# Router logits as transposed wide products, one softmax for four token tiles, and the bias rows, the keys and the bank load in another order

## The chip, the cores and the metric

The kernel runs on the 8 cores of one Trainium2 chip. Each core has one sequence half: four batches of 1024 tokens, 512 tokens a core. The cores do not talk to each other; each core holds what it needs of the half before its own. The metric is device microseconds of the slowest core, the median of several executions.

## What is computed

The reference is a two-layer decoder. Layer 0 is an attention with a delta rule and a router, a cross attention with a relative position bias, and a quantised feed-forward; layer 1 is an attention over a bank of 2048 keys, a second cross attention and a spline feed-forward; a layer norm follows each. The change lies in the end of the first attention, where a router mixes four outputs per head:

```python
h1 = jax.nn.silu(router_feat @ r_w1 + r_b1)
logits = (h1 @ r_w2 + r_b2).reshape(B, L, H, 4)
p = jax.nn.softmax(logits, -1)        # then kept away from 0 by a floor of 0.01
# the four outputs of each head, weighted by p, are summed, RMS-normed and sent through Wo
# x = layernorm(x + that)
```

`r_w1` is 312 x 624, `r_w2` 624 x 16 (4 heads, 4 outputs). Behind it, the cross attention needs keys and values of a context of 77 tokens (`xattn_wk`, `xattn_wv`) and a bias looked up by the distance of query and key.

## The kernel before

The program is a row of blocks. In a block each engine has its own list of instructions, written out by hand, with semaphores between engines; at a block's end all five engines meet before the next block begins. The block of this change is `route` (line 1348), with `with nc.Block()` at line 1402; the cross attention follows in the next block (line 2495), whose SP list begins with the late loads (line 2498). All DMAs are issued by SP, in the order of its list.

The 512 tokens of a core are four tiles of 128 (`NB`). The router's 624 hidden units are five chunks of at most 125 (`RC`, `RM`). Lists in `route`, as far as the change touches them:

- **SP** (1404 to 1422): the norm and head loads, then 21 `rest_loads` for later blocks, then the bank keys (`bv`, 2 MB, line 1412). Then it waits until ScalarE has copied the bias rows (`b_c`), stores them to DRAM (`biasrow`, 1415), waits for the store to land, and issues 16 loads that read them back shifted, one per pair of heads and near tile (1422).
- **TensorE** (1425 to 1512): turns the features (1428) and the context (1433); five hidden products of 512 tokens each (1439), on top of what an earlier block put into the banks; the sum of the ternary weights (1442); the logits, for each half and each tile five products with the hidden units as stationary and `rw2`, 16 columns, as moving operand (1449), so tokens land on partitions; the bias rows (1455) and the far bias (1456); `join` per tile (1464: weighted outputs are transposed and added), `sums` (1473), `scales` (1483), `attn_out` (1490); last the keys and values of the context (1511). The order of the tail is join 0, 1, 2, sums(0), join 3, scales(0), sums(1), attn_out(0), scales(1), attn_out(1), keys.
- **ScalarE**: Silu per chunk (1525), the Exp table, Exp per half (1530), the bias copies (1535, 1536), Sign of the second ternary weight (1538), square and copy of each joined tile (1543, 1544), the masked key copies (1551), Sign of the first ternary weight (1553).
- **VectorE**: ternary sums (1573, 1574), norm weights (1581 to 1584), the two lifts of the ternary weights (1587), then the softmax in two halves of two tiles, woven with the weighing of the outputs (`weigh`, 1608), then `mix_scale`, `scale_mix`, the residual (1647) and the layer norm (1649, run by the helper of line 262).

Waits are `wait_ge` on the engine's own list: a waiting instruction holds all behind it on its engine. `do(..., lag=n)` makes an engine wait for its own instruction n back.

Of the kernel before, what the change touches and what calls it, by code (L numbers as in the profile page):

```python
# [23 lines left out]
P = 128  # L24
# [100 lines left out]
def decoder(nc, A, out):  # L125
    ctx = ExitStack()
    with ctx:
# [1220 lines left out]
        def route(retired):  # L1348
# [4 lines left out]
            with st:  # L1353
# [6 lines left out]
                h1 = tb("h1", [RM, RC, G])  # L1360
                lg = tb("lg", [P, NB * H, NOUT])
# [27 lines left out]
                r1, r1c, r2, lr, ex = (lsem(n) for n in ("router_h", "router_h_silu", "logits", "logits_less_max", "logits_exp"))  # L1389
# [12 lines left out]
                with nc.Block() as block:  # L1402
                    @block.sync
                    def _(sp):
# [7 lines left out]
                        load(sp, bv[:, :, :], chunks(A["L1_attn_k"]), gram_in)  # L1412

# [4 lines left out]
                        for b in range(NEAR):  # L1418
                            for h in range(0, XH, 2):
                                slot = (h % 8) // 2 * 4 + h // 8 * 2  # L1420
                                src = biasrow[h:h + 1, b * P:b * P + 1]
                                sp.dma_start(bias[:, b, slot:slot + 2, :], bass.AP(src.tensor, src.offset, [[1, P], [BROW, 2], [1, MEM]])).then_inc(bias_in, 16)

                    @block.tensor
                    def _(pe):
# [14 lines left out]
                        pe.wait_ge(c_tc, 1)  # L1440
                        pe.wait_ge(ws_p, 1)
                        pe.matmul(PS[:, 5, 480:482], ones[:, :], wsum[:, :], start=True, stop=True).then_inc(ws_r, 1)

                        for half in range(2):
                            for b in tiles_of(half):
                                for m_ in range(RC):
                                    w = min(RM, RH - m_ * RM)
                                    pe.wait_ge(r1c, m_ + 1)
                                    m = pe.matmul(PS[:, 6 + half, b * 16:(b + 1) * 16], h1[0:w, m_, b * P:(b + 1) * P], rw2[0:w, m_, :], start=m_ == 0, stop=m_ == RC - 1)
                            m.then_inc(r2, 1)  # L1450
# [5 lines left out]
                        pe.matmul(PS[:, 4, 2 * P:2 * P + XH], onehot[:, BROW - P:BROW], relb[:, :], start=True, stop=True).then_inc(b_p, 1)  # L1456

# [48 lines left out]
                        pe.wait_ge(ws_t, 1)  # L1506
                        for kind in range(2):
                            for o in range(ND):
                                at = (ND * (1 + kind) + o) * MEM
                                for c in range(ND):  # L1510
                                    m = pe.matmul(PS[:, 5, at:at + MEM], xwkv[:, c, kind * D + o * P:kind * D + (o + 1) * P], cT[:, c, :], start=c == 0, stop=c == ND - 1)
                        m.then_inc(k_p, 1)

                    @block.scalar
                    def _(act):
# [11 lines left out]
                        for half in range(2):  # L1527
                            act.wait_ge(lr, half + 1)
                            v = lg[:, half * NB // 2 * H:(half + 1) * NB // 2 * H, :]
                            do(act.activation(v, v, ACT.Exp), ex, lag=1)  # L1530
# [6 lines left out]
                        act.wait_ge(lift_r, 1)  # L1537
                        do(act.activation(f2[:, :, :].rearrange("p c n -> p (c n)"), w2f, ACT.Sign, bias=lift[:, 0:1]), lag=1)
# [7 lines left out]
                        act.wait_ge(k_p, 1)  # L1546
                        act.wait_ge(xz, 2)
                        for c in range(ND):
                            at = (ND + c) * MEM
                            for j in range(2):  # L1550
                                do(act.activation(xk[:, c, j, 0:MEM], PS[:, 5, at:at + MEM], ACT.Copy, scale=headmask[:, j:j + 1]), xk_c, lag=1)
# [12 lines left out]
                    def _(dve):  # L1564
# [21 lines left out]
                        for n, wf in enumerate((w2f, w1f)):  # L1586
# [3 lines left out]
                        HB = NB // 2  # L1590
                        lgs = [lg[:, k * HB * H:(k + 1) * HB * H, :] for k in range(2)]
                        lms = [lm[:, k * HB * H:(k + 1) * HB * H] for k in range(2)]

                        def softmax(k, ready):

                            dve.wait_ge(r2, k + 1)
                            yield do(dve.tensor_tensor(lgs[k].rearrange("p (b h) i -> p b (h i)", b=HB), PS[:, 6 + k, k * HB * 16:(k + 1) * HB * 16].rearrange("p (b n) -> p b n", b=HB), rows(rb2[:, :], HB), ALU.add), lag=ready)
                            yield do(dve.tensor_reduce(lms[k], lgs[k], X, ALU.max), lag=ready)
# [1141 lines left out]
```

## Time and profile before

| | us |
|---|---|
| median of 2 runs | 482.36 (480.79 to 483.94) |
| profiled execution | 483.72 |
| its span, slowest core (core 1) | 481.9 |
| spans of the other cores | 474.3 to 477.3 |
| busy on core 1: PE / DVE / ScalarE | 406.7 / 313.3 / 216.9 |
| mean granted PE clock, core 1 | 0.911 |

A span goes from the first to the last instruction of a core; the profiled time holds the launch around it too. PE is TensorE's matmul, DVE is VectorE, ACT is ScalarE, POOL is GpSimd, SP the engine that issues DMAs. PE's busy time has the matmuls' modelled ends in it and overlaps. The granted clock is 1.00 at 2.4 GHz and 0.50 at 1.2 GHz. Times in rows are microseconds from the span's start.

### The profile page before, as it was taken

To read this page: it belongs to the slowest core of one execution; us is meant where nothing else is said; L and a number is where in the kernel's file an instruction comes from. 1 tells how busy PE (TensorE), PEld (TensorE's weight loads), DVE (VectorE), ACT (ScalarE), POOL (GpSimd) and SP (SyncE) were. 2 spreads that over 40 slices of the span, in tenths; PEclk is the share of its full clock that TensorE was granted. 3 is DMA by queue.
4 is the path that set the end of the run, shared out by engine and by line. 5 is a ranking of instruction groups with operands and counts; after the bars stand their busy time and mean duration, and the time that the engine had idled before them with its cause. 6 is when DMAs were issued, how large, how long until landed. Compare 5 with 4: busy or idle time off the path is not lost.

```text
span 481.9 us, 6806 instructions; the slowest of 8 cores (474.3 to 481.9 us)
## 1 busy us (share of the span) xinstructions
PE 406.7 (84%) x2231; PEld 310.5 (64%) x2231; DVE 313.3 (65%) x855; ACT 216.9 (45%) x602; POOL 69.5 (14%) x88
## 2 busy tenths in 40 slices
PE   8997998879889998288997888899999987995940
PEld 3555547879776488255785377578888877883520
DVE  1797867848997794536678987474504325586757
ACT  1596247665634441243784753121223385961200
POOL 8940204511038200001010000000000000002000
PEclk9998999989999959779799999999999797997575
DMA  7630000000031146670000405000000000000001
GB/s 201 161 105 1 1 0 1 1 3 1 1 111 64 31 122 165 112 210 1 2 0 1 175 1 175 1 1 1 0 0 1 0 2 1 2 0 0 2 0 44
DMA packets 22852, 20.52 MB, mean 43 GB/s; under 512 B 10523, under 2 KB 21304, under 8 KB 22304
## 3 DMA queue, kind: packets, MB, share of 16 engines
q1 hardware_dynamic: 22656, 20.04, 15.2%
q8 instruction: 18, 0.29, 0.2%
q0 software_dynamic: 160, 0.04, 0.2%
q14 instruction: 18, 0.15, 0.1%
HBM read 19.51 MB, written 0.56 MB: 42 GB/s over the span
## 4 chain that ended last, share of the span: by engine, by line
PE 34%; DVE 14%; ACT 6%; issue 3%; ACTq 0%; DVEq 0%
PE PS L2193 6%; PE PS L2200 6%; PE PS L1721 5%; PE PS L1703 3%; PE PS L2281 2%; PE PS L2157 2%; ACT sc L1731 2%; PE PS L2658 2%; DVE sc L1767 1%; PE PS L2273 1%; PE PS L304 1%; PE PS L1834 1%; PE PS L1712 1%; PE PS L1996 1%; PE PS L2171 1%
## 5 line engine op out<-in xcount | busy, mean ns | idle before, releaser
L2193 PE MATMUL PS<-bias,bk 128*128 128x256 f32 x128 | 32.8, 381 | 1.5 <-ACT bias L310 1.5
L2200 PE MATMUL PS<-bv,xvw 128*128 128x256 f32 x128 | 32.5, 379 | 0.0
L2234 ACT ACTIVATE xvw<-PS 128x256 f32<-128x256 f32 x32 | 12.3, 385 | 40.8 <-PE PS L2193 40.7
L1731 ACT ACTIVATE sc<-PS,minus_max,rq 128x78 f32<-128x78 f32 x64 | 25.9, 437 | 5.4 <-DVE minus_max L1760 5.3
L2550 POOL TENSOR_TENSOR resid<-xa,bet 128x512 f32<-128x512 f32 x2 | 2.5, 1266 | 176.7 <-DVE xa L262 176.7
L2193 PEld LDWEIGHTS PS<-bias,bk 128*128 128x128 f32 x128 | 24.0, 190 | 5.1 <-ACT bias L310 2.0
L2200 PEld LDWEIGHTS PS<-bv,xvw 128*128 128x128 f32 x128 | 24.3, 190 | 3.4
L1721 PE MATMUL PS<-xvw,pT 128*128 128x256 f32 x80 | 20.2, 407 | 0.2 <-ACT pT L1739 0.2
L1721 PE MATMUL PS<-O,pT 128*128 128x256 f32 x80 | 18.8, 387 | 0.2 <-ACT pT L1739 0.2
L1170 DVE SCALAR_TENSOR_TENSOR branch<-ywq,midw,branch 128x512 f32<-128x512 f32 x24 | 18.7, 778 | 0.3
L310 ACT ACTIVATE xT<-PS 128x512 f32<-128x512 f32 x8 | 4.8, 598 | 29.7 <-PE PS L304 29.7
L505 DVE SCALAR_TENSOR_TENSOR acckv<-rawkv,convw,acckv 128x512 f32<-128x512 f32 x24 | 18.0, 823 | 0.0
L1721 PEld LDWEIGHTS PS<-xvw,pT 128*128 128x128 f32 x80 | 15.8, 204 | 3.4 <-issue 1.2
L1703 PE MATMUL PS<-O,hidden 128*128 128x160 f32 x64 | 15.0, 406 | 3.2 <-ACT spare L1734 2.3
L1721 PEld LDWEIGHTS PS<-O,pT 128*128 128x128 f32 x80 | 15.3, 196 | 2.3 <-issue 0.4
L2281 PE MATMUL PS<-xT,ywq 128*128 128x256 f32 x64 | 15.3, 387 | 1.5 <-ACT xT L310 1.5
L1703 PEld LDWEIGHTS PS<-O,hidden 128*128 128x128 f32 x64 | 13.6, 272 | 4.0 <-ACT spare L1734 2.9
L304 PE MATMUL PS<-ident,xa 128*128 128x128 f32 x24 | 4.9, 350 | 13.0 <-PEq L1402 8.5
L2243 DVE TENSOR_TENSOR xb<-xa,PS 128x512 f32<-128x512 f32 x2 | 1.4, 688 | 21.8 <-PE PS L2200 21.8
L1731 ACT ACTIVATE sc<-sc,minus_max 128x77 f32<-128x77 f32 x32 | 11.1, 349 | 9.4 <-DVE minus_max L1753 9.4
L1712 PE MATMUL PS<-ident,sc 128*128 128x128 f32 x80 | 11.6, 286 | 3.6 <-DVE sc L1767 3.6
L1739 ACT ACTIVATE pT<-PS 128x512 f32<-128x512 f32 (+1 forms) x24 | 11.2, 526 | 7.6 <-PE PS L1712 7.4
(491 smaller groups left out, 1052.9 us busy)
## 6 DMA issues: line engine op xcount, KB each, us to landing
bk<-in_L_xattn_Wkv SPq DMA_DIRECT2D x1, 2048.0 KB
bv<-in_L_attn_k SPq DMA_DIRECT2D x1, 2048.0 KB, 14.8
bk<-in_L_attn_kT SPq DMA_DIRECT2D x1, 2048.0 KB, 8.0
bv<-in_L_attn_v SPq DMA_DIRECT2D x1, 2048.0 KB, 8.3
bias<-biasrow SPq DMA_DIRECT2D x16, 77.0 KB, 3.8
ywq<-in_L_ffn_w1T SPq DMA_DIRECT2D x1, 1024.0 KB, 6.2
ywo<-in_L_ffn_w2T SPq DMA_DIRECT2D x1, 1024.0 KB, 9.6
ywq<-in_L_xattn_Wq SPq DMA_DIRECT2D x1, 1024.0 KB, 7.9
```

What stands on the lines that cost most here:

```text
L304: m = pe.transpose(PS[:, self.banks[half], (c * HALF + i) * P:(c * HALF + i + 1) * P], self.src[:, b, c * P:(c + 1) * P], ident[:, :])
L505: do(dve.scalar_tensor_tensor(acc_of(o, own), raw_of(o, own, k), convw[:, o, k:k + 1], acc_of(o, own), ALU.mult, ALU.add), convd if k == K ...
L1170: do(dve.scalar_tensor_tensor(dst, v, by, dst, ALU.mult, ALU.add), br_r if job == len(taps) - 1 else None, lag=0 if same else 1)
L1703: m = pe.matmul(PS[:, bank, first * KP:(first + 2) * KP], lhs, rhs, start=True, stop=True)
L1712: m = pe.transpose(PS[:, 4 + n, k % 4 * P:(k % 4 + 1) * P], sc[:, b % 2, :, :].rearrange("p h m -> p (h m)")[:, k * P:(k + 1) * P], ident[ ...
L1721: m = pe.matmul(PS[:, 7, 0:D], pT[:, k, :], self.valued[:, k, :], start=k == 0, stop=k == KC - 1)
L1731: do(act.activation(sc[:, b % 2, s, 0:self.keys], src, ACT.Exp, bias=nm[:, b % 2, s:s + 1], scale=1.0 if self.rq is None else self.rq[:, b ...
L1739: do(act.activation(pT[:, ks[0]:ks[-1] + 1, :].rearrange("p k i -> p (k i)"), PS[:, 4 + n, 0:len(ks) * P], ACT.Copy), self.copied, lag=1)
L2193: m = pe.matmul(PS[:, 4 + k % 2, 0:W], bk[:, c, n * P:(n + 1) * P], xsT[:, c, half * W:(half + 1) * W], start=c == 0, stop=c == ND - 1)
L2200: m = pe.matmul(PS[:, 6 * half + i, 0:D], gl[:, k % 3, i * P:(i + 1) * P], bv[:, n, :], start=n == 0, stop=n == BC - 1)
L2234: do(act.activation(gl[:, k % 3, :], PS[:, 4 + k % 2, 0:W], ACT.Gelu), b_g)
L2281: m = pe.matmul(PS[:, base + 1 + j % 3, o % 2 * W:(o % 2 + 1) * W], ywq[:, c, o * P:(o + 1) * P], xT[:, c, half * W:(half + 1) * W], start ...
```

## The change

The logits are made transposed: `rw2` is stationary and the hidden units move, 512 tokens at a time, so that the 16 logits land on 16 partitions; each chunk's product stands two chunks behind its hidden product. VectorE copies the result out of PSUM, TensorE turns it back in four transposes, and one softmax runs on all four tiles before the four weighings. The keys' products and their copies move to the front, beside the bias rows; the lifts and the first Sign move behind the weighings and the mix copies; SP's bank load moves behind the bias loads.

```diff
# SP
-                        load(sp, bv[:, :, :], chunks(A["L1_attn_k"]), gram_in)
                         sp.wait_ge(b_c, 3)
                         sp.dma_start(biasrow[:, :], browsb[:, :]).then_inc(b_out, 16)
                         sp.wait_ge(b_out, 16)
...
+                        load(sp, bv[:, :, :], chunks(A["L1_attn_k"]), gram_in)
# TensorE
-                        for m_ in range(RC):
-                            pe.wait_ge(ftc, 1)
-                            pe.matmul(PS[0:w, R1_BANKS[m_], :], rw1f[...], fT[:, :], ...).then_inc(r1, 1)
-                        (weight sum)
-                        for half in range(2):
-                            for b in tiles_of(half):
-                                for m_ in range(RC):
-                                    pe.wait_ge(r1c, m_ + 1)
-                                    m = pe.matmul(PS[:, 6 + half, b * 16:(b + 1) * 16], h1[0:w, m_, b * P:(b + 1) * P], rw2[0:w, m_, :], ...)
-                            m.then_inc(r2, 1)
+                        def hidden_chunk(m_):
+                            pe.matmul(PS[0:w, R1_BANKS[m_], :], rw1f[...], fT[:, :], ...).then_inc(r1, 1)
+                        def logits_of(m_):
+                            pe.wait_ge(r1c, m_ + 1)
+                            m = pe.matmul(PS[0:H * NOUT, 6, :], rw2[0:w, m_, :], h1[0:w, m_, :], start=m_ == 0, stop=m_ == RC - 1)
+                            if m_ == RC - 1:
+                                m.then_inc(r2, 1)
+                        pe.wait_ge(ftc, 1)
+                        hidden_chunk(0)
+                        hidden_chunk(1)
+                        for m_ in range(2, RC):
+                            hidden_chunk(m_)
+                            logits_of(m_ - 2)
+                            if m_ == 3:
+                                (weight sum)
+                        logits_of(RC - 2)
+                        logits_of(RC - 1)
+                        pe.wait_ge(r2c, 1)
+                        for b in range(NB):
+                            m = pe.transpose(PS[:, 7, b * 16:(b + 1) * 16], lT[:, b * P:(b + 1) * P], ident[0:H * NOUT, 0:H * NOUT])
+                        m.then_inc(r2t, 1)
                         (bias rows, far bias)
+                        pe.wait_ge(ws_t, 1)
+                        (keys' products, moved here from behind attn_out(1))
                         def scales(half):
-                            pe.wait_ge(lr, 2)
# ScalarE
-                        for half in range(2):
-                            act.wait_ge(lr, half + 1)
-                            do(act.activation(v, v, ACT.Exp), ex, lag=1)
+                        act.wait_ge(lr, 1)
+                        do(act.activation(lg[:, :, :], lg[:, :, :], ACT.Exp), ex, lag=1)
                         (bias copies)
-                        act.wait_ge(lift_r, 1)
-                        (Sign of f2)
+                        act.wait_ge(k_p, 1)
+                        (four key copies, moved here)
                         (square and copy of the joined tiles)
+                        act.wait_ge(lift_r, 1)
+                        (Sign of f2)
# VectorE
+                        dve.wait_ge(r2, 1)
+                        do(dve.tensor_copy(lT[:, :], PS[0:H * NOUT, 6, :]), r2c)
+                        dve.wait_ge(r2t, 1)
+                        (add of the second bias, max, subtract, wait for Exp, sum, reciprocal, scale, floor: all tiles at once)
+                        for b in range(NB):
+                            (weigh tile b)
                         for n, wf in enumerate((w2f, w1f)):
                             do(dve.tensor_scalar(wf, wf, wsc[:, 1 - n:2 - n], ROUND, ALU.mult, ALU.add), lift_r, lag=1)
-                        (softmax in two halves, woven with weigh(0) to weigh(3))
```

## Rows read from the trace of the kernel before

**Rows 1.** View of cores: span, and mean granted PE clock.
```profile
core 1: 481.9 us, clock 0.911
...
core 4: 474.7 us, clock 0.924
```
**Rows 2.** Timeline, SP of core 1: start, duration, queue, line, DMA, count.
```profile
180.38 0.43 SPq L205 DMA_DIRECT2D bv<-in_L_attn_k  x1
180.86 8.71 SPq L1415 DMA_DIRECT2D biasrow<-browsb  x1
195.40 8.31 SPq L1422 DMA_DIRECT2D bias<-biasrow  x16
204.08 0.37 SPq L205 DMA_DIRECT2D ywq<-in_L_xattn_Wq  x1
```
**Rows 3.** Timeline, PE of core 1 (idle time before in brackets).
```profile
162.93 4.55 PE L1439 MATMUL PS<-fT,rw1f 56*125 56x512 f32 x10
...
167.65 5.76 PE L1449 MATMUL PS<-rw,h 125*128 125x16 f32 x40
173.35 2.14 PE L1455 MATMUL PS<-onehot,relb 32*16 32x512 f32 x4
...
175.95 8.07 PE L1464 MATMUL PS<-ident,wO 128*128 128x128 f32 x48
183.86 0.95 PE L1473 MATMUL PS<-msw,mixsq 128*128 128x4 f32 x8
...
193.70 1.91 PE L1511 MATMUL PS<-cT,xwkv 128*128 128x77 f32 x16
...
263.31 2.72 PE L2658 MATMUL PS<-ywo,yv 128*128 128x256 f32 x18
```
**Rows 4.** Timeline, DVE of core 1.
```profile
171.29 1.28 DVE L1587 TENSOR_SCALAR ywq<-ywq,wsc 128x2048 f32<-128x2048 f32 x1
...
172.92 0.19 DVE L1599 TENSOR_TENSOR lg<-lg,lm 128x32 f32<-128x32 f32 x1
...
174.44 1.23 DVE L1608 TENSOR_TENSOR wO<-O,lg 128x1024 f32<-128x1024 f32 x1
...
178.28 2.36 DVE L1608 TENSOR_TENSOR wO<-O,lg 128x1024 f32<-128x1024 f32 x2
...
197.20 1.38 DVE L262 TENSOR_SCALAR xa<-xb,mv,rstd 128x256 f32<-128x256 f32 x4
...
218.56 0.69 DVE L1878 COPY xvw<-PS 128x512 f32<-128x512 f32 x1 [3.12 <-PE PS L2658]
```
**Rows 5.** Timeline, ScalarE of core 1, its last work in the block.
```profile
196.54 2.02 ACT L1553 ACTIVATE xwkv<-ywq,lift 128x2048 bf16<-128x2048 f32 x1
```
**Rows 6.** Timelines of core 4: SP's store and bias loads, DVE's last norm step.
```profile
180.95 4.60 SPq L1415 DMA_DIRECT2D biasrow<-browsb  x1
191.45 8.34 SPq L1422 DMA_DIRECT2D bias<-biasrow  x16
...
196.89 1.38 DVE L262 TENSOR_SCALAR xa<-xb,mv,rstd 128x256 f32<-128x256 f32 x4
```
**Rows 7.** Timeline, DVE of core 5: first instruction of the next block.
```profile
196.46 0.23 DVE L2556 CAST identb<-ident 128x128 bf16<-128x128 f32 x1 [0.54 <-PEq L1402]
```
**Rows 8.** Stretches, core 1: length, busy time per engine (instructions), PE clock, DMA.
```profile
161.00:168.00 7.00, 6.56 (x25) 3.19 (x24) 4.81 (x7) 4.16 (x8) 0.96 (x1) 1.00 0.26 53
168.00:172.00 4.00, 4.00 (x34) 4.00 (x33) 3.63 (x11) 1.75 (x3) 0.20 (x1) 0.86 0.53 124
172.00:176.00 4.00, 4.00 (x14) 2.27 (x14) 3.32 (x11) 0.23 (x1) 0.00 (x0) 0.50 0.71 207
176.00:180.00 4.00, 4.00 (x20) 4.00 (x20) 3.80 (x8) 3.03 (x6) 0.00 (x0) 0.50 0.20 27
180.00:184.00 4.00, 4.00 (x34) 4.00 (x33) 0.64 (x1) 1.15 (x4) 0.00 (x0) 0.86 0.28 48
```
**Rows 9.** DMA issues, 120 to 206 us: KB each, us from issue to landing.
```profile
bias<-biasrow SPq DMA_DIRECT2D x16, 77.0 KB, 3.8
```

More of the change, by code:

```diff
@@ new lines, in _ @@
+                        pe.wait_ge(ftc, 1)
[5 more added lines that the diff above has]
+                            if m_ == 3:
+                                pe.wait_ge(c_tc, 1)
+                                pe.wait_ge(ws_p, 1)
+                                pe.matmul(PS[:, 5, 480:482], ones[:, :], wsum[:, :], start=True, stop=True).then_inc(ws_r, 1)
@@ L1504, in _ @@
                         attn_out(1)
[L1506 to L1512, printed above, removed]
                     @block.scalar
@@ L1536, in _ @@
                         do(act.activation(far[:, :].rearrange("p (q a r) -> p a q r", q=4, a=2), PS[:, 4, 2 * P:2 * P + XH].rearrange("p (a q r) -> p a q r", a=2, q=4), ACT.Copy), b_c, lag=1)
-                        act.wait_ge(lift_r, 1)
-                        do(act.activation(f2[:, :, :].rearrange("p c n -> p (c n)"), w2f, ACT.Sign, bias=lift[:, 0:1]), lag=1)
+                        act.wait_ge(k_p, 1)
+                        act.wait_ge(xz, 2)
+                        for c in range(ND):
+                            at = (ND + c) * MEM
+                            for j in range(2):
+                                do(act.activation(xk[:, c, j, 0:MEM], PS[:, 5, at:at + MEM], ACT.Copy, scale=headmask[:, j:j + 1]), xk_c, lag=1)
                         for b in range(NB):
@@ L1544, in _ @@
                             do(act.activation(mixT[:, :, b * P:(b + 1) * P], PS[:, b, 0:D].rearrange("p (c i) -> p c i", c=ND), ACT.Copy), mt_c, lag=1)
[L1546 to L1551, printed above, removed]
+                        act.wait_ge(lift_r, 1)
+                        do(act.activation(f2[:, :, :].rearrange("p c n -> p (c n)"), w2f, ACT.Sign, bias=lift[:, 0:1]), lag=1)
                         act.wait_ge(lift_r, 2)
@@ L1591, in _ @@
[L1591 to L1598, printed above, removed]
-                            yield do(dve.tensor_tensor(lgs[k], lgs[k], bc(lms[k], NOUT), ALU.subtract), lr, lag=ready)
-                            dve.wait_ge(ex, k + 1)
-                            do(dve.tensor_reduce(lms[k], lgs[k], X, ALU.add))
-                            do(dve.reciprocal(lms[k], lms[k]))
-                            do(dve.tensor_tensor(lgs[k], lgs[k], bc(lms[k], NOUT), ALU.mult))
-                            yield do(dve.tensor_scalar(lgs[k], lgs[k], 1.0 - 4.0 * 0.01, 0.01, ALU.mult, ALU.add))
@@ L1606, in weigh @@
-                        def weigh(b):
-                            p = lg[:, b * H:(b + 1) * H, :].rearrange("p h i -> p i h")
-                            do(dve.tensor_tensor(wO[b].rearrange("p (i h d) -> p i h d", i=NOUT, h=H), O4[:, b, :, :].rearrange("p i (h d) -> p i h d", h=H), bc(p, DH), ALU.mult), wgh, lag=1)
-                        first, second = softmax(0, 0), softmax(1, 0)
-                        for _ in range(4):
-                            next(first)
-                        weigh(0)
```

34 lines of the change are left out of this document (19 added, 15 removed).

## The prediction, made before the change was run

> **What bounds it now.** I read the view of cores first. The program ends with its slowest core, core 1, whose span is several microseconds above that of core 4 [rows 1]. The profiled execution took 483.72 us, 1.82 us more than that span, and the two runs shown have a median of 482.36 us. So I make the sum against 483.72 and take 1.36 us off at the end.
>
> All engines meet between two blocks, and the change lies in the block before the meeting at 204.1. So I asked each engine's timeline what it does last there. SP is last on core 1 [rows 2]. It reaches the bank keys' load at 180.38, then the store of the bias rows, whose issue alone takes 8.71 us behind that 2 MB load. It waits for the store to land and then issues 16 bias loads from 195.40 to 203.71. The next block's first DMA starts at 204.08. PE's last are the key products, to 195.61 [rows 3], DVE ends at 198.58 [rows 4], ScalarE at 198.56 [rows 5]. The 5.5 us before the meeting belong to SP alone. On core 4 the same queue ends at 199.79 and its DVE at 198.27 [rows 6], so there SP costs 1.5 us; on core 5 DVE itself is last, and 0.54 us pass between its end and its next instruction [rows 7]. What SP costs thus differs by core, and the slowest core has the whole of it.
>
> Behind SP the second bound is a chain through PE and DVE: hidden products, logits, softmax, weighing, three joins, sums, mix scale, attention out, norm. PE is busy in all of 168 to 184, but its granted clock is 1.00 up to 168, falls in 168 to 172, is 0.50 from 172 to 180 and comes back in 180 to 184 [rows 8]. It fell after the narrow logits (16 moving columns) had begun. The three joins and the first sums stand in that stretch, 7.91 us from 175.95 to 183.86 [rows 3]. 20 join instructions in 4.00 us at 0.50 are 0.20 us each; at 1.00 half of it, and the 48 would take 4.8 us.
>
> **SP's queue.** The change moves one DMA, the bank load, behind the store and 16 bias loads. SP is at that place at 180.38, and it is not the bias copies that hold it: the bias products end at 176.1 at the latest (below), with their three copies right behind. Store: its issue costs between 0.43 us, as the bank load's there, and 8.71 us as now. I take 0.5, because what it stood behind is gone. Landing: now 14.5 us from issue to the next DMA; the bias loads take 3.8 us to land [rows 9], and I take that, being of like size and behind like traffic. So 180.4 + 0.5 + 3.8 = 184.7, and 16 loads of 8.31 us end at 193.0. The bank load follows; the load that follows those 16 today (204.08) took 0.37 us, so SP ends at 193.4. This is hidden under DVE, whose end I get at 197.5; cover is 4 us. Late next: the bank keys land some 13 us later, and the next block's loads queue behind them. The first product that needs those loads is at 263.31 [rows 3], the bank keys are read after it, so this costs nothing unless it exceeds tens of us.
>
> **PE and DVE, step by step.** The five hidden products take 4.55 us, 0.91 each [rows 3]. Removed: 40 instructions of narrow logits, 167.65 to 173.35. Added: five logits products of 512 moving columns. They aren't in the trace; the bounds are 0.91 us each at full clock, as the hidden ones, and 1.82 at half. I take 0.91, because the hidden products are nearest (same moving columns, same stream) and ran at 1.00. Ten products from 162.93 end at 172.0, with the weight-sum product between them at 172.1. Silu keeps pace, two chunks ahead.
>
> Then a round trip that wasn't there: DVE copies 16 x 512 (a 512-column copy from PSUM takes 0.69 us [rows 4]), PE turns it in four transposes (the 16 key instructions take 1.91 us, 0.12 each [rows 3]; with the wait for the last I take 0.6), and the add, max and subtract on twice the columns are three small DVE steps of 0.19 us and their gaps, 0.7. Logits less maximum are ready at 172.1 + 0.7 + 0.6 + 0.8 = 174.2, against 173.11 today. From there to the first weighing 1.33 us pass today (Exp and four DVE steps); the doubled columns add little, so it starts at 175.5. Four weighings of 1.23, then 1.16 each, end at 176.75, 177.9, 179.1 and 180.2. Today the first ends at 175.67 and the last at 180.64: one softmax costs the first tile 1.1 us and gives the last 0.4.
>
> The two lifts of the ternary weights (1.28 us each) move from before the softmax to behind the weighings, 180.2 to 182.7 on DVE; the next DVE step waits for the sums, which I get at 183.6, so they are hidden by 0.9 us. Their Sign on ScalarE moves behind the mix copies and has until the end of the block; without that cover each costs 2.0 us.
>
> On PE the bias products (2.6 us today at 0.50, half of it at full clock) and the key products (1.91 us) fill the wait for the first weighing: 173.5 + 1.3 + 1.9 = 176.7 at full clock, which I take, since logits precede them at 1.00; wholly at half clock it is 173.5 + 2.6 + 3.8 = 179.9, and the meeting moves by up to 3.1 us, to 201.1 (479.4 us). The key products leave the end of PE's list, where nothing waited for them.
>
> Joins begin at 176.75 instead of 175.95, and end 4.8 us later, 181.55, if the clock stays at full. But between the last logits product and the first join PE waits for the copy and runs narrow and short products, as it did when it fell; so I put half clock over 2 us of the joins, 1 us more: sums begin at 182.7 instead of 183.86. Bounds: 181.55, and 184.66 if the joins take today's 7.91. All behind it keeps its order, so DVE ends 1.1 us earlier, at 197.5; with the 0.54 of core 5 the next block begins at 198.0.
>
> **Sum.** 204.08 - 198.0 = 6.1 us; 483.72 - 6.1 = 477.6, less 1.36 is 476.3 us. Another core can now be the last, its later stages being as long; I say 477.0, own range 475 to 479.5.
>
> At one place the Trainium skill says otherwise. PE was busy 4.00 us of 4.00 from 172 to 176 and again from 176 to 180, with 0.50 granted [rows 8]. The Trainium skill, "TensorE: Matmul & The Clock Gate", section "What's actually happening", holds that the monitor sets the clock by how busy PE has recently been; by that the clock would not have fallen here, and the trace disagrees. By the rule the new block keeps full clock as well, which is the first rival below.
>
> **Rivals.**
> *Clock never falls (475.1).* Wide products, bias and keys keep PE at 1.00; joins end at 181.55, 1.15 us earlier than I take. For it: 161 to 168 at 1.00 with wide products. Against: the gap of the round trip and the bias products, which ran wholly at 0.50.
>
> *Clock falls earlier (483.0, slower than before).* The place is the interleaved run of hidden and logits products: the bias products, which also have 16 outputs, ran only at 0.50 and did not bring the clock back; if the logits with their 16 outputs let it go too, it falls at about 168, as now. Four products are left then, 3.6 us become 7.3, so logits end near 175.8; the turns (1.2), bias (2.6) and keys (1.9 to 3.8) follow at half clock, and joins start near 182.5, 6.5 us later than now. They take 4.8 to 7.9 us: sums at 187.3 to 190.4, 3.4 to 6.5 us later. The meeting then lies at 198.58 + 0.54 + 3.4 to 6.5 = 202.5 to 205.6, and the time between 480.8 and 483.9; I take 483.0. From 5.0 us on, it eats all that SP gives. Speaking for it: nothing in the trace shows a 16-output product at full clock. Against: the fall follows narrow, not wide products.
>
> *SP stays last (482).* If the store waits for the traffic ahead of it, not for the bank load, 180.4 + 14.5 + 8.3 + 0.4 = 203.6, and the meeting stays at 204. For it: the row loads just ahead are large too. Against: the store issues in 4.60 us on core 4 [rows 6] and 8.71 on core 1, with the same small loads ahead, so its time follows the bank load's traffic.
>
> **How the numbers follow.** My forecast 0.50, clock never falls 0.08, clock falls earlier 0.28, SP stays last 0.10, none of them 0.04. 474 to 484.5 holds about 8 in 10: it takes in both clock cases and the SP one, and leaves out the scatter of the runs (3.15 us between two) at its ends. About 2% is what a measurement of this kernel can tell from no change. All four cases lie within 2% of 482.36 (472.7 to 492.0). Faster than that needs all gains and a luckier clock in later stages: 0.05. Slower needs the early fall and a longer half-clock stretch behind it: 0.03. That leaves 0.92.
>
> **What would show it.** SP's bias loads end near 193, the bank load is its last issue, and the next block begins some 0.5 us after DVE's last norm step. Granted clock 1.00 up to 172, the wide logits 0.9 us each, joins begin near 176.8 (in core 1's times) and take about 6 us. Wide logits of 1.7 us or more, and joins beginning after 181, would be the early fall; bias loads ending after 198 would be the SP case. I am wrong in sign if DVE's norm ends later than 203.5 on the slowest core.

## The result, and the profile after

The median is now 479.12 us against 481.26 us for the kernel before in the same comparison: ratio 0.995, 95% interval [0.994, 0.996]. That is 2.1 us, within 2%. The forecast was 477.0, 5.4 us below the 482.36 shown then. In part of the runs told of below, one or both dies ran the program at a lower granted clock (a core at 0.77 to 0.89 on average, where others have 0.91 to 0.94); the ratios leave these times out, and a kernel that has no other time is read on its undisturbed cores alone.

The profiled execution took 479.11 us. In the view of cores the slowest is core 1 again, 4.6 us shorter than in [rows 1], and core 4 is 1.8 us longer:

```profile
core 1: 477.3 us, clock 0.921
...
core 4: 476.5 us, clock 0.930
```

SP of core 1 (timeline: start, duration, queue, line, DMA, count) answers to [rows 2]:

```profile
179.43 0.42 SPq L1414 DMA_DIRECT2D biasrow<-browsb  x1
183.20 8.31 SPq L1421 DMA_DIRECT2D bias<-biasrow  x16
191.56 1.44 SPq L205 DMA_DIRECT2D bv<-in_L_attn_k  x1
199.07 0.37 SPq L205 DMA_DIRECT2D ywq<-in_L_xattn_Wq  x1
```

The store's issue takes 0.42 us instead of 8.71, the loads begin 3.8 us after it instead of 14.5, and SP is done at 193.00. Then it waits 6 us for the others. PE of core 1, for [rows 3]:

```profile
162.23 2.84 PE L1439 MATMUL PS<-fT,rw1f 56*125 56x512 f32 x6
165.00 1.03 PE L1444 MATMUL PS<-h,rw 125*16 125x512 f32 x2
165.96 1.12 PE L1439 MATMUL PS<-fT,rw1f 56*125 56x512 f32 x2
167.01 1.03 PE L1444 MATMUL PS<-h,rw 125*16 125x512 f32 x2
...
169.33 2.75 PE L1444 MATMUL PS<-h,rw 125*16 125x512 f32 x6
172.93 0.41 PE L1463 MATMUL PS<-ident,lT 16*128 16x16 f32 x4 [0.84 <-DVE lT L1598]
173.27 1.16 PE L1469 MATMUL PS<-onehot,relb 32*16 32x512 f32 x4
...
174.68 2.01 PE L1477 MATMUL PS<-cT,xwkv 128*128 128x77 f32 x16
176.95 7.06 PE L1486 MATMUL PS<-ident,wO 128*128 128x128 f32 x48 [0.26 <-DVE wO L1611]
183.85 0.95 PE L1495 MATMUL PS<-msw,mixsq 128*128 128x4 f32 x8
```

The logits run at full rate: six instructions, which are three products, in 2.75 us. The 0.84 in brackets is PE's wait for the copy that turns them round, the 0.26 the wait for the first weighing. DVE of core 1, for [rows 4, 7]:

```profile
172.19 0.68 DVE L1598 COPY lT<-PS 16x512 f32<-16x512 f32 x1 [1.45 <-PE PS L1444]
...
173.96 0.23 DVE L1602 TENSOR_TENSOR lg<-lg,lm 128x64 f32<-128x64 f32 x1
...
175.67 4.63 DVE L1611 TENSOR_TENSOR wO<-O,lg 128x1024 f32<-128x1024 f32 x4
...
184.91 0.17 DVE L1621 TENSOR_SCALAR ms<-PS 128x8 f32<-128x8 f32 x1 [2.21 <-PE PS L1495]
...
197.18 1.38 DVE L262 TENSOR_SCALAR xa<-xb,mv,rstd 128x256 f32<-128x256 f32 x4
199.10 0.23 DVE L2550 CAST identb<-ident 128x128 bf16<-128x128 f32 x1 [0.54 <-PEq L1403]
```

DVE is now last in the block, at 198.56, and the next block begins 0.54 us later. The 2.21 us before L1621 say that DVE itself waits for PE's sums. The same stretches as in [rows 8] (length; busy time of PE, weight load, DVE, ScalarE and GpSimd; PE clock; DMA):

```profile
161.00:168.00 7.00, 6.87 (x21) 2.26 (x19) 4.72 (x6) 3.61 (x7) 1.16 (x1) 1.00 0.30 53
168.00:172.00 4.00, 4.00 (x11) 1.05 (x10) 1.81 (x9) 2.18 (x3) 0.00 (x0) 1.00 0.50 125
172.00:176.00 4.00, 3.16 (x23) 2.23 (x22) 2.57 (x9) 1.06 (x4) 0.00 (x0) 1.00 0.66 224
176.00:180.00 4.00, 3.74 (x21) 3.59 (x20) 4.00 (x4) 0.98 (x4) 0.00 (x0) 0.57 0.20 37
180.00:184.00 4.00, 4.00 (x39) 4.00 (x38) 2.69 (x3) 1.32 (x4) 0.00 (x0) 1.00 0.41 64
```

The granted clock is 1.00 through logits and bias, and then has one stretch of half clock, 3.4 us (176.6 to 180.0), where before it was 10.2 us. On this core it falls at the end of the keys, 0.4 us before the first join; on four others (0, 4, 5, 6) it falls while the keys still run.

All eight cores do the same work from their F-transposes on (TensorE's turning of the router's features, line 1428), but start it anywhere from 157 to 162 us. So I count from the start of those transposes on each core. Core 1 (us):

| end or start of | before | predicted | after |
|---|---|---|---|
| last logits product ends | 11.83 | 10.5 | 11.19 |
| first weighing starts | 12.85 | 13.9 | 14.78 |
| first join starts | 14.36 | 15.2 | 16.06 |
| first sums start | 22.27 | 21.1 | 22.95 |
| DVE ends | 36.99 | 35.9 | 37.67 |
| SP's last issue ends | 42.12 | 31.8 | 32.11 |
| meeting, next block begins | 42.49 | 36.4 | 38.17 |

In the column of before the last logits are those of the second half of the tiles; its first weighing follows the first half. PE and DVE did not get earlier, though half clock shrank from 10.2 to 3.4 us: the first weighing starts 1.9 us later, and that takes it all. What is left is SP. The bank keys, issued 11 us later, cost nothing further on: PE runs into the first product that needs the next block's loads (258.67, for 263.31 in [rows 3]) and into the first that reads the bank keys (274.7) without a wait.

### The profile page after: what moved, and what is told of

Read it like the earlier page. It is cut to its first block, busy times and chain, and to the rows that moved or that the text cites. A ratio compares the mean times of both kernels' runs of the same rounds, so it can differ in the third digit from the quotient of the medians.

```text
span 477.3 us, 6744 instructions; the slowest of 8 cores (473.4 to 477.3 us)
## 1 busy us (share of the span) xinstructions
PE 404.3 (85%) x2205; PEld 304.0 (64%) x2205; DVE 313.1 (66%) x849; ACT 216.7 (45%) x601; POOL 70.3 (15%) x88
## 4 chain that ended last, share of the span: by engine, by line
PE 35%; DVE 14%; ACT 6%; issue 3%; ACTq 0%; DVEq 0%
PE PS L2187 6%; PE PS L2194 6%; PE PS L1715 5%; PE PS L1697 3%; PE PS L2275 2%; PE PS L2151 2%; ACT sc L1725 2%; PE PS L2652 2%; DVE sc L1761 1%; PE PS L2267 1%; PE PS L304 1%; PE PS L1828 1%; PE PS L1706 1%; PE PS L1990 1%; PE PS L2165 1%
## 5 line engine op out<-in xcount | busy, mean ns | idle before, releaser
L705 PE MATMUL PS<-ywq,T_own 128*128 128x512 f32 x32 | 14.5, 595 | 0.0
```

Of the source, the lines that this page charges most:

```text
L705: m = pe.matmul(PS[:, TAP_BANK, :], tap_of(k), window(0, k, KM), start=k == 0, stop=k == KM - 1)
```

## The experiments

The stages of all kernels, by the same count, as means over the cores named (all eight where nothing is said; else the undisturbed ones):

| kernel | logits end | weighing | first join | first sums | DVE end | meeting (range) | half clock in the stage |
|---|---|---|---|---|---|---|---|
| before | 12.62 | 12.86 | 15.15 | 22.88 | 37.61 | 40.12 (38.92–42.49) | 10.2 or 13.7 on all |
| after | 11.19 | 14.78 | 16.24 | 23.06 | 37.78 | 38.28 (37.87–39.51) | 3.4 on seven, 6.8 on one |
| e1_bank_last | 12.42 | 12.86 | 14.96 | 22.48 | 37.20 | 37.70 (37.48–39.11) | 10.2 or 13.7 on all |
| e2_router_only | 11.19 | 14.78 | 16.36 | 23.21 | 37.93 | 39.03 (37.89–40.10) | 3.4 or 6.8 on seven |
| e4_fill | 11.19 | 14.93 | 16.21 | 21.67 | 36.39 | 36.89 (36.88–36.90) | none |
| e5_grouped | 10.60 | 14.19 | 15.47 | 21.24 | 35.96 | 36.46 (36.14–37.46) | 3.4 on two |
| e9_no_max, 4 cores | 11.19 | 14.26 | 16.31 | 23.07 | 37.78 | 38.28 (36.24–39.51) | none, 3.4, 6.8, 6.8 |
| e11_gap, 6 cores | 10.60 | 14.19 | 15.47 | 23.13 | 37.85 | 38.35 (37.76–38.94) | 3.4 on three, 6.8 on three |
| e10_gap_no_max, 6 cores | 10.60 | 13.68 | 14.95 | 21.31 | 36.03 | 36.53 (35.64–37.03) | 3.4 on four, none on two |

**Which part gives the time?** Theory 1: SP's queue alone. Its rival: the router. First the bank load alone, in the kernel before:

```diff
-                        load(sp, bv[:, :, :], chunks(A["L1_attn_k"]), gram_in)   # ahead of the store
 (store, wait, 16 bias loads)
+                        load(sp, bv[:, :, :], chunks(A["L1_attn_k"]), gram_in)
```

> The kernel before with one edit: the bank keys' load stands behind the 16 bias loads. Narrow logits, two softmax halves and keys at the end stay. Theory 1 (the gain is SP's queue): the changed kernel gains 2.1 us of 481.26, and this one does the same, 479.1 us (478.5 to 479.8); the meeting follows DVE's last norm step by 0.54 us, and its clock still falls for some 10 us at the narrow logits. Theory 2 (the gain is the full clock of the wide logits and joins): the queue gives little by itself, 481 us, since the block would then wait for DVE at nearly the old time.

Measured: 478.61 us, ratio 0.995 [0.992, 0.998], as much as the whole change. DVE is last on all eight cores. SP of its core 3:

```profile
179.85 0.43 SPq L1413 DMA_DIRECT2D biasrow<-browsb  x1
183.22 8.55 SPq L1420 DMA_DIRECT2D bias<-biasrow  x16
191.81 1.58 SPq L205 DMA_DIRECT2D bv<-in_L_attn_k  x1
198.83 0.37 SPq L205 DMA_DIRECT2D ywq<-in_L_xattn_Wq  x1
```

The other half, the kernel after with the bank load ahead of the store again:

```diff
+                        load(sp, bv[:, :, :], chunks(A["L1_attn_k"]), gram_in)
                         sp.wait_ge(b_c, 3)
                         (store, wait, 16 bias loads)
-                        load(sp, bv[:, :, :], chunks(A["L1_attn_k"]), gram_in)
```

> The changed kernel with one edit taken back: the bank keys' load stands ahead of the store of the bias rows again. Theory 1: SP ends last again, the store waits behind 2 MB, and the time is that of before, 481.3 us (480.6 to 482). Theory 2: the shorter half-clock stretch keeps its gain, 479.5 us.

Measured: 481.21 us, ratio 1.000 [0.997, 1.004]. SP is last once more on four cores (1, 2, 5, 6). On core 6 DVE waits 2.54 us for the next block (SP's timeline, then DVE's):

```profile
178.96 0.45 SPq L205 DMA_DIRECT2D bv<-in_L_attn_k  x1
179.45 6.10 SPq L1416 DMA_DIRECT2D biasrow<-browsb  x1
191.40 8.44 SPq L1423 DMA_DIRECT2D bias<-biasrow  x16
```

```profile
196.36 1.38 DVE L262 TENSOR_SCALAR xa<-xb,mv,rstd 128x256 f32<-128x256 f32 x4
200.28 0.23 DVE L2551 CAST identb<-ident 128x128 bf16<-128x128 f32 x1 [2.54 <-PEq L1403]
```

Both runs agree: the move of one DMA is the gain. The router's part cannot be told from nothing: the interval reaches from 1.6 us faster to 1.8 us slower. With SP out of the way it makes the stage a little longer, 38.28 to the meeting in the kernel after against 37.70 in e1_bank_last.

**What does the half clock cost?** Two products whose results nobody reads, in the two places where PE waits or runs narrow products:

```diff
+                        pe.matmul(PS[:, 2, 0:512], ident[:, :], xT[:, 0, 0:512], start=True, stop=True)
                         pe.wait_ge(r2c, 1)
...
                         (bias products)
+                        pe.matmul(PS[:, 2, 0:256], ident[:, :], xT[:, 0, 0:256], start=True, stop=True)
                         (keys' products)
```

> The changed kernel with two products more on TensorE, whose results nobody reads: one of 512 moving columns while it waits for the copied logits, one of 256 between the bias rows and the keys. Theory A (the joins, half of them at half clock for 3.4 us, hold the block's end): the clock stays at 1.00 up to the joins' end, the joins take 5.2 us instead of 6.9, the keys end 0.5 us later; net 1.1 us off each core, 478.0 us. Theory B (the start of the joins, by the keys and the weighing, counts more, or the clock falls all the same): 479.1 to 479.8 us.

Measured: 478.43 us, ratio 0.996 [0.993, 0.998]. Stretches of its core 1, columns as above:

```profile
172.00:176.00 4.00, 4.00 (x17) 1.73 (x16) 1.89 (x7) 0.95 (x4) 0.00 (x0) 1.00 0.89 173
176.00:180.00 4.00, 4.00 (x37) 4.00 (x36) 3.93 (x6) 1.53 (x8) 0.00 (x0) 1.00 0.32 38
180.00:184.00 4.00, 4.00 (x39) 4.00 (x38) 3.44 (x3) 1.17 (x4) 0.00 (x0) 1.00 0.49 71
```

No core falls, the first sums come 1.4 us earlier on average, and the meeting stands at 36.9 on all eight. So the clock's price in this stage is 1.3 to 1.4 us for one stretch of 3.4 us (core 1's first sums: 22.95 against 21.67; the joins of core 1 take 6.89 us up to the sums, 5.46 at full clock). The time, though, cannot be told from that of the kernel after: the two intervals overlap.

**What does the alternation cost?** Five hidden products in a row, then five logits products:

```diff
                         for m_ in range(2, RC):
                             hidden_chunk(m_)
-                            logits_of(m_ - 2)
-                            (weight sum at m_ == 3)
-                        logits_of(RC - 2)
-                        logits_of(RC - 1)
+                        (weight sum)
+                        for m_ in range(RC):
+                            logits_of(m_)
```

> The changed kernel with the five hidden products in a row and the five logits products behind them, not interleaved. In the changed kernel a product that follows one of the other kind starts about 1.0 us after it, one that follows its own kind 0.9 us. Theory A (changing from one kind to the other costs 0.1 us each time): logits end 0.5 us earlier in the block, 478.6 us. Theory B (TensorE would wait for Silu, two chunks behind being too little or just enough): logits end at the same time or later, 479.1 us or more.

Measured: 478.91 us, ratio 0.993 [0.990, 0.996]. A product is a pair of instructions. In a row of one kind the next pair starts 0.86 us behind the last; in the kernel after it starts 0.96 us behind a logits pair that stands alone (165.00 to 165.96 in its rows above) and 1.05 behind a hidden pair (165.96 to 167.01). The lengths of rows, 1.03 and 1.12 us there, also hold the modelled end of the last instruction. PE of core 1 of the grouped kernel:

```profile
167.53 4.47 PE L1444 MATMUL PS<-h,rw 125*16 125x512 f32 x10
...
176.86 5.62 PE L1484 MATMUL PS<-ident,wO 128*128 128x128 f32 x48 [0.26 <-DVE wO L1609]
182.32 0.95 PE L1493 MATMUL PS<-msw,mixsq 128*128 128x4 f32 x8
```

The logits end 0.59 us earlier on every core. The second row is the joins at full clock throughout: 5.46 us from their start to the sums. Unexpected: six of eight cores had no half clock here, without any filler.

**Does the wait for the copy make the clock fall?** Grouped, with a filler in that wait only:

```diff
+                        pe.matmul(PS[:, 2, 0:448], ident[:, :], xT[:, 0, 0:448], start=True, stop=True)
                         pe.wait_ge(r2c, 1)
```

> The kernel after with all five hidden chunks in a row and then the five logits products, and one product of 448 columns (0.79 us at the 0.90 of a 512-column one) that fills the 0.84 us in which TensorE waits for the copy of the logits. Theory C, half clock comes from that idle stretch and costs the two disturbed cores of the run grouped alone 1.3 us: no core shows half clock between 10 and 20 us, the first sums come at 20.9 on all eight, the meeting at 36.15 on all eight. If the stretch of half clock has another cause, two or more cores still show 3.4 us of it and sums at 22.1. Time under C 478.0 to 478.6 (478.9 for grouped alone, whose last cores come 0.2 to 1.3 us earlier).

It gave no time; two cores were undisturbed. Core 1 had no half clock and met at 36.18, core 0 had 3.4 us of it and met at 37.44. On core 0 the clock fell with the wait filled, against theory C.

**What holds the joins, the weighing or the keys?** The softmax without its maximum:

```diff
 do(dve.tensor_tensor(lg, PS, rows(rb2[:, :], NB), ALU.add), lr)
-do(dve.tensor_reduce(lm[:, :], lg[:, :, :], X, ALU.max))
-do(dve.tensor_tensor(lg[:, :, :], lg[:, :, :], bc(lm[:, :], NOUT), ALU.subtract), lr)
```

> The kernel after, with the softmax's maximum and its subtraction left out (the exponential of the plain logits; the quotient is the same). All times count from the end of a core's F-transposes' start. Theory S, the path from the last logits to the first weighing (3.6 us in the kernel after, where the weighing starts at 14.78) sets the joins: two operations of 0.22 and 0.23 us with a gap of 0.03 behind each go, the weighing starts at 14.3 on all cores and the joins on most cores start 0.4 to 0.5 earlier, 15.55 to 15.65 instead of 16.05; the meeting comes 0.4 to 0.5 earlier, 37.8 on average. Rival K, the keys' products hold the joins: these end at 15.8 in the kernel after, 0.26 before the first join, so the joins start at 15.8 at best and the meeting moves 0.2 or less. Time 478.6 under S, 478.9 under K, against 479.1 for the kernel after.

It gave no time. On the four undisturbed cores the weighing starts at 14.26, as both theories have it. The joins split. PE of core 4, at full clock, and of core 2, where half clock began at 14.4:

```profile
174.23 2.01 PE L1477 MATMUL PS<-cT,xwkv 128*128 128x77 f32 x16
176.08 5.57 PE L1486 MATMUL PS<-ident,wO 128*128 128x128 f32 x48
```

```profile
171.20 3.14 PE L1477 MATMUL PS<-cT,xwkv 128*128 128x77 f32 x16
174.14 7.73 PE L1486 MATMUL PS<-ident,wO 128*128 128x128 f32 x48
```

Neither row of joins has a wait in brackets: the keys run right into them, at 15.63 and at 16.73. So rival K holds for this kernel. On core 4 it is close: by the 1.28 us from weighing to join of other kernels the weighing alone would have let the join start at 15.54, so 15.63 also lies in theory S's range, and only the missing wait decides. In the kernel after the keys were next in line behind the weighing, by 0.26 us at full clock: four cores start their joins there with the weighing (16.05) and four later (16.18 to 16.77), held by keys at half clock.

The keys behind everything else:

```diff
-                        (keys' products ahead of join(0), their copies ahead of the mix copies)
                         attn_out(1)
+                        (keys' products; on ScalarE their copies just ahead of the Sign of f1)
```

> The kernel after, with the keys' sixteen products and their copies behind the last attn_out, where TensorE waits for nothing. Theory S (the first weighing sets the joins' start): the first join starts where it did, at 16.05, on the cores on which it started there; TensorE now idles 2.3 us between the bias products and the join, so the granted clock falls to half at least as long as before (3.4 us) and more likely 6.8 us, the first sums come at 23.0 to 24.7 instead of 23.06 on average, and the time is 478.5 to 481. Rival K (the keys hold the joins): the first join starts before 15.9 on most cores, the first sums at 22.7 or earlier. Under both the keys cost nothing where they now stand, or at most 2 us before the block's end if the end waited for them.

It gave no time, and every core had been disturbed before this stage, so only distances inside it count. On all eight the first join starts 1.28 us behind the first weighing's start: with the keys gone, the weighing holds it, as theory S says. Half clock in the joins is 3.4 us on three cores and 6.8 on five. PE of core 1:

```profile
191.28 0.39 PE L1470 MATMUL PS<-relb,onehot 32*128 32x16 f32 x2
193.88 7.25 PE L1478 MATMUL PS<-ident,wO 128*128 128x128 f32 x48 [2.20 <-DVE wO L1611]
```

So the keys' move ahead of the joins neither holds these nor brings them forward, unless half clock stretches the keys.

Grouped, the filler and no maximum together:

```diff
+                        (five hidden products, then five logits products, as in e5_grouped)
+                        pe.matmul(PS[:, 2, 0:448], ident[:, :], xT[:, 0, 0:448], start=True, stop=True)
                         pe.wait_ge(r2c, 1)
-                        (maximum and its subtraction, on DVE)
```

> The three together: grouped, the filler of 448 columns, and the softmax without its maximum. The weighing starts at 13.7, 0.5 earlier than grouped alone; the keys' products end at 15.2, so the first join starts at 15.2 and not at 15.0 (only 0.25 of the 0.5 is got), the first sums at 20.7, the meeting at 35.9 on all cores, against 38.3 in the kernel after and 40.1 before. By the worst core that is 3.6 us better than after; the time follows only as far as the late cores are late in this stage, as far as the runs so far show a third of it: 477.5 to 478.5, against 481.3 before and 479.1 after.

It gave no time. On its two undisturbed cores the weighing started at 13.7, the joins at 15.09 and 15.18 and the meeting came at 35.70 (no half clock) and 37.33 (3.4 us). On the core at full clock the step-by-step figures held to 0.2 us; the other lost 1.6 us to the clock.

**A version meant to beat both.** In the grouped kernel, three of the keys' eight products take the filler's place:

```diff
+                        pe.wait_ge(ws_t, 1)
+                        (keys' products 0 to 2)
                         pe.wait_ge(r2c, 1)
                         (transposes, bias products)
-                        (keys' products 0 to 7)
+                        (keys' products 3 to 7)
```

With the maximum:

> The kernel after with the five hidden chunks in a row, then the five logits products, and three of the keys' eight products (of two instructions each, 0.25 us a product) in the 0.84 us in which TensorE waits for the copy of the logits; the other five where all eight stood. Last logits 10.6, first weighing 14.2, the keys end some 0.75 earlier than in grouped alone, which frees nothing there as the weighing comes later; the joins start 1.28 behind the first weighing's start, 15.5, the first sums come at 20.9 without a fall of the clock, 22.2 with one of 3.4 us. Theory C (the waiting gap brings the fall) has no core with half clock; the run with a filler in that gap speaks against it, and by that some cores have it still. Meeting 36.2 or 37.5, time 477.5 to 479.

Measured: ratio 0.995 [0.993, 0.997]. All eight cores had half clock, three of the six undisturbed ones 6.8 us, and the meeting came at 38.35, no better than in the kernel after. The wait for the copy was full and the clock fell all the same. But the wait was moved rather than taken out: PE of core 1 now idles 0.93 us before the joins, and as that wait begins the clock falls, at 172.0; on cores 0, 2 and 4 it falls just behind the start of the joins (timeline of core 1; then its stretches, columns as above):

```profile
170.68 1.34 PE L1464 MATMUL PS<-cT,xwkv 128*128 128x77 f32 x10
172.95 8.41 PE L1488 MATMUL PS<-ident,wO 128*128 128x128 f32 x48 [0.93 <-DVE wO L1613]
```

```profile
168.00:172.00 4.00, 3.98 (x27) 2.84 (x26) 2.57 (x9) 1.06 (x4) 0.00 (x0) 1.00 0.51 155
172.00:176.00 4.00, 3.07 (x15) 3.05 (x15) 4.00 (x4) 0.97 (x4) 0.00 (x0) 0.50 0.48 44
```

So this run speaks against the wait for the copy as the cause, but not against waits in general; core 0 of e7_grouped_fill, where PE has neither wait, does. The expected 36.2 to 37.5 missed.

Without the maximum:

```diff
-do(dve.tensor_reduce(lm[:, :], lg[:, :, :], X, ALU.max))
-do(dve.tensor_tensor(lg[:, :, :], lg[:, :, :], bc(lm[:, :], NOUT), ALU.subtract), lr)
```

> The same, and the softmax without its maximum. The first weighing starts at 13.7. If the keys held the joins in the run without the maximum (they ended at 15.6 there, the first join began with them, though the weighing stood ready at 15.5), the joins now follow the weighing again: first join 14.95 to 15.0, first sums 20.4 at full clock (21.0 there on its one such core), 21.7 with a fall of 3.4 us; meeting 35.6 or 37.0 against 38.3 in the kernel after. If something else holds them, the first join stays at 15.2 or later, as in the run of the three together. Time: the stage is 1.3 to 2.7 us shorter on every core, so 476.5 to 478, if the slowest core's time follows its stage; 478.5 to 479 if what sets the time lies in other stages' spread.

PE of its core 1:

```profile
172.01 0.89 PE L1464 MATMUL PS<-cT,xwkv 128*128 128x77 f32 x6
...
174.68 1.34 PE L1464 MATMUL PS<-cT,xwkv 128*128 128x77 f32 x10
176.43 5.62 PE L1488 MATMUL PS<-ident,wO 128*128 128x128 f32 x48 [0.42 <-DVE wO L1611]
181.90 0.95 PE L1497 MATMUL PS<-msw,mixsq 128*128 128x4 f32 x8
```

The joins follow the weighing again (0.42 in brackets) and start at 14.95 on all eight cores: the keys were what held them at 15.2 to 15.6. The meeting is at 36.53, 1.8 us before that of the kernel after and 3.6 before that of the kernel before. No whole time came of it, since at least one pair of cores was disturbed in each run. The spans of undisturbed cores (granted clock over 0.92) are what there is: 26 of this kernel from 470.6 to 475.0, mean 473.0; 82 of the kernel after beside it from 469.2 to 477.2, mean 475.1. By these it is 2.1 us better. But the kernel before, run beside them, has 475.1 by the same count (96 spans), so this count does not see the gain of the change itself; that the time of this kernel is better was not measured.

**Which filler kept the clock up?** The kernel after with only the one between bias and keys:

```diff
                         (bias products)
+                        pe.matmul(PS[:, 2, 0:256], ident[:, :], xT[:, 0, 0:256], start=True, stop=True)
                         (keys' products)
```

> The kernel after with only the second of the two filler products: 256 columns (0.45 us) between the bias products and the keys, and none in the wait for the copy. Theory C2, the fall of the clock comes of what runs between the logits and the joins (products of 16 and 77 columns) and not of the wait: no half clock, or on fewer cores than the eight of eight in the kernel after, first sums at 21.7 to 22.7. Theory C, the wait brings it: half clock on eight cores as in the kernel after, first sums at 22.7 to 24.3, and later than there by up to 0.4 as the keys end later. Time 478.3 to 479.6.

It gave no time. In the stage itself all eight cores can be read: logits and weighing come at 11.19 and 14.78 on each, and the clock of the other four was lowered from 204 us on only. Five had no half clock (first sums 21.52, meeting 36.7) and three had 6.8 us of it (24.7, 39.9). In the kernel after all eight fell, in its first profile and in its repeat below. So theory C2 holds on five cores and not on three: the second filler by itself keeps the clock up on some cores, both together on all. The first by itself was not run in the kernel after. Which cores fell is taken up under what stays open.

The kernel after once more, beside the last three:

> The kernel after itself, beside the three others on one chip. By the profile of it: first weighing 14.8 from the F-transposes' start, first sums 22.7 to 24.3, meeting 37.9 to 39.5, SP done at 29 to 32 on every core. Time 478.5 to 479.8, 0.4 to 0.6% under the kernel before.

Measured: ratio 0.998 [0.993, 1.003], a wider interval, which holds no change as well as the first result. The stage repeats to a few hundredths: weighing at 14.78 on all cores, sums 22.66 to 24.29, meeting 37.88 to 39.52, half clock on all eight.

## Why the prediction was right, and where it missed

The time fell by less than 2%, as forecast, and lies in the range of 474.0 to 484.5, but near the upper edge of the likeliest case's own range (475 to 479.5). The wide range holds the unchanged 482.36 too; of the 5.4 us that the sum gave, 2.1 were measured.

*SP's queue: as predicted.* Store 0.42 us (taken 0.5), next DMA 3.8 us after it (taken 3.8 + 0.5), bias loads 8.31 us, SP done at 32.1 against 31.8. The bank load's issue took 1.44 us rather than 0.37. That the rival "SP stays last" fell is seen in e1_bank_last, where nothing else is changed.

*The logits at full clock: as predicted*, and the rival "clock falls earlier" fell: 1.00 up to 176, where [rows 8] have 0.50. Products with 16 outputs do run at full clock here.

*The logits' end, 0.69 us late: a term mis-sized.* I took 0.91 us for each of ten products, from five alike in a row. With the two kinds alternating, a product that stands alone takes 0.96 to 1.05 us from start to start, where one in a row takes 0.86. e5_grouped gives 0.59 of it back.

*Softmax and weighing, 0.2 us late.* From the logits less maximum to the first weighing it is 1.48 us, not the 1.33 of the halves: the doubled columns and the larger steps (0.22 to 0.25 us instead of 0.19) do add something.

*The joins, 0.94 us longer: the term that was most mis-sized.* I halved 0.20 us to 0.10 an instruction, 4.8 us, and put half clock over 2 us, 1 us more. The 20 instructions that I divided by count those that only reach into the stretch; from start to start a join instruction of before takes 0.213 us at half clock and 0.112 at full. At full clock the joins take 5.46 us up to the sums (e5_grouped). The dip came about where I had put it, on all eight cores, but is 3.4 us long (6.8 on core 4) and costs 1.43 (6.89 less 5.46). The rival "clock never falls" is what e4_fill shows; it does not happen by itself in the kernel after.

Together 0.69 + 0.2 + 0.94 is 1.8 us, just the difference between 36.4 and 38.2. So the 1.1 us that PE and DVE were to come earlier are 0.7 us later on core 1, and the meeting moves 4.3 us there instead of 6.1.

*From core 1 to the time: the step that failed.* Of core 1's 4.3 us the medians keep 2.1. I summed on the slowest core of one execution, whose 483.72 us is 2.5 above the median of before's runs (481.26), while the profiled 479.11 of after is on its own. So the sum's 477.6 is 1.5 us under that execution (1.8 in this stage and 0.4 behind it, less 0.7 by which core 1 came to the stage earlier), and the 1.36 us that I took off for the median were not there. In before's execution SP ended 5.1 us behind DVE on core 1 and 4.95 on core 3, but 1.4 to 2.2 on four others and before DVE on two. The mean meeting of the eight cores moves from 40.12 to 38.28, by 1.84 us, which is close to the 2.1. I had written that what SP costs differs by core, and then gave the time nearly all of core 1's.

The other kernels that gave a time can be held against this. Counted by mean meetings their gains over before are 2.4 us (e1_bank_last), 1.1 (e2_router_only), 3.2 (e4_fill) and 3.7 (e5_grouped), and each lies in the interval of its ratio (0.9 to 4.0; 1.8 slower to 1.6 faster; 0.8 to 3.4; 2.0 to 4.8). Counted by the last core to meet, of before and of each, they would be 3.4, 2.4, 5.6 and 5.0, and the last three lie outside. The intervals are wide, and each mean is of one execution: behind the meeting the cores of before took 276.5 us on average and those of after 277.5, so that the mean span of these two executions falls by 0.7 us only. That the mean sets the time is an agreement, not shown.

*The clock rule of the Trainium skill.* In 172 to 176 the PE of the kernel after was busy 3.16 of 4.00 us, and the clock fell right behind, which looks like the rule of the Trainium skill, "TensorE: Matmul & The Clock Gate", section "What's actually happening", that the clock follows how busy PE has been. But e11_gap was busy 3.98 of 4.00 in the four microseconds ahead of its fall at 172 (core 1), and core 0 of e7_grouped_fill was busy without a break from 168 to its fall at 175.4. As far as the profile's busy share, which has modelled ends in it, is what the rule means by busy, these traces disagree with it, as [rows 8] do.

*What stays open.* What brings the half clock in this stage. One thing goes with it. In e12_fill_second the five cores without half clock here are just those that already had a stretch of 3.4 us between 100 and 103 us from the span's start, and the three with it had none there. The same split, without an exception, is seen in e5_grouped (six without, two with), in e10_gap_no_max on all eight cores (three and five), on the four undisturbed cores of e9_no_max (one and three) and on the two each of e7_grouped_fill and e8_all (one and one). The cores with that earlier stretch also come to the stage later (159.2 to 161.7 us; the others 157.2 to 160.6). It is not enough by itself: in the kernel after, its repeat and e11_gap cores with such a stretch fell too. So in those six versions the clock stays up on cores with that history and on no other; only e4_fill, with both fillers, keeps it up on a core without it (core 6). Whether the earlier stretch is a cause was not tested. And since most cores that fall here came to the stage early, a gain in the stage's clock need not be one in the time. In e5_grouped six cores have spans of 470.4 to 474.9 us, where the kernel after has 473.4 to 477.3; cores 2 and 3, at 477.2 and 476.9, were granted 0.81 in two later stretches of 15.1 us each, from 314 us on, and set that execution's time.

## What to carry to other kernels

Where a queue is last at a meeting, price it on every core and put their mean beside the slowest core's figure: here the profiled execution before was 2.5 us above the median, and core 1's figure twice the gain (4.3 against 2.1), while the mean (1.8) came near. Look for a load of megabytes ahead of a small store with a dependent chain on one queue: here moving that one DMA gave all that the whole change gave. When a stage gets its clock back but its first consumer starts later, look at which of the two sets the next wait, and what is late just behind it: here the keys were, by 0.26 us.

## What the runs showed of the hardware that I had not expected

Two products of 512 columns that differ in kind, one after the other in turn, take 0.96 and 1.05 us from start to start; in a row of a kind they take 0.86 (e5_grouped). Five products with 16 outputs and 512 moving columns ran at 1.00 to their end, where the clock fell to 0.50 for 10.2 us during 40 instructions with 16 moving columns (core 1). Cores with the same instructions differ in whether half clock comes at all (e12_fill_second: none on five, 6.8 us on three). The store of the bias rows took 3.6 to 8.9 us to issue behind a 2 MB load on its queue (eight cores of before, two of them in [rows 2, 6]), and 0.42 to 0.44 without it (eight cores of after).
